# Grouped attention: four heads' values in one 512-column product, probabilities scaled on GpSimd

**Trace summary.** The page is one execution under the profiler, slowest core; times in us unless marked ns, Lnnn a source line. Parts: engine busy times, 40 slices in busy tenths (PEclk is TensorE's granted clock), DMA queues, the critical chain, the costliest instruction groups (busy, mean ns, idle before and its releaser), DMA issues. The chain is left out here.

```text
span 2108.5 us, 30129 instructions
## 1 busy us (share of the span) xinstructions
PE 1843.8 (87%) x10644; PEld 1284.0 (61%) x10644; DVE 1233.1 (58%) x2706; ACT 828.4 (39%) x1739; POOL 235.7 (11%) x270
## 2 busy tenths in 40 slices
PE   5899999989989998995678874589899899898999
PEld 3566647856865884783345552457657567476776
DVE  4443466547647654655767776876475565654443
ACT  2222263335326325333666664543243243432222
POOL 1111130002003002002100002700000000000221
PEclk9999999999999999997899996899999999998999
DMA  5300010000000000002010003020000000000000
GB/s 233 141 1 1 1 72 1 1 11 1 1 2 10 1 1 11 1 1 90 32 40 12 2 2 150 1 117 1 1 10 0 10 0 0 10 0 0 1 1 20
DMA packets 12498, 52.12 MB, mean 25 GB/s; under 512 B 1888, under 2 KB 3168, under 8 KB 9824
## 3 DMA queue, kind: packets, MB, share of 16 engines
q1 hardware_dynamic: 12384, 50.54, 6.3%
HBM read 49.49 MB, written 1.05 MB: 24 GB/s over the span
## 5 line engine op out<-in xcount | busy, mean ns | idle before, releaser
L676 ACT ACTIVATE l1x_shared<-l1x_ps_s,l1x_small 128x640 f32<-128x640 f32 (+1 forms) x128 | 120.0, 938 | 282.2 <-DVE l1x_small L523 282.2
L521 DVE TENSOR_REDUCE l1x_small<-l1x_ps_s 128x1 f32<-128x640 f32 (+1 forms) x128 | 114.0, 891 | 113.0 <-PE l1x_ps_s L733 113.0
L754 PE MATMUL l1x_ps_o<-l1x_v,l1x_shared 128*128 128x128 f32 x1408 | 178.5, 275 | 1.6 <-DVE l1x_shared L538 1.6
L676 ACT ACTIVATE l3x_shared<-l3x_masked,l3x_small 128x512 f32<-128x512 f32 x128 | 92.4, 722 | 200.9 <-DVE l3x_small L528 200.9
L754 PEld LDWEIGHTS l1x_ps_o<-l1x_v,l1x_shared 128*128 128x128 f32 x1408 | 167.3, 192 | 2.3 <-DVE l1x_shared L538 2.3
L754 PE MATMUL l3x_ps_o<-l3x_v,l3x_shared 128*128 128x128 f32 x1024 | 137.1, 277 | 3.2 <-DVE l3x_shared L538 3.2
L528 DVE CUSTOM_DVE_ANT_0 l3x_masked<-l3x_ps_s,weights 128x512 f32<-128x512 f32 x128 | 88.2, 691 | 83.5 <-PE l3x_ps_s L730 83.5
L730 PE MATMUL l1x_ps_s<-l1x_kT,l1x_qT 128*128 128x512 f32 x256 | 133.3, 603 | 0.0
L730 PE MATMUL l3x_ps_s<-l3x_kT,l3x_qT 128*128 128x512 f32 x256 | 132.6, 600 | 0.0
L754 PEld LDWEIGHTS l3x_ps_o<-l3x_v,l3x_shared 128*128 128x128 f32 x1024 | 125.2, 193 | 3.9 <-DVE l3x_shared L538 3.9
L1112 PE MATMUL l0f_ps_u<-weights,l0f_xnT 128*128 128x512 f32 (+1 forms) x320 | 126.4, 538 | 0.0
(11 more groups left out here) (410 smaller groups left out, 3680.1 us busy)
## 6 DMA issues: line engine op xcount, KB each, us to landing
weights<-in_ctxT SPq DMA_DIRECT2D x12, 512.0 KB, 4.1
weights<-in_l0f_d SPq DMA_DIRECT2D x1, 2176.0 KB, 22.9
weights<-in_l0f_g SPq DMA_DIRECT2D x1, 2112.0 KB, 15.6
weights<-in_l0f_u SPq DMA_DIRECT2D x1, 2112.0 KB, 19.9
l0x_ctxT<-in_ctxT SPq DMA_DIRECT2D x4, 512.0 KB, 9.7
l0x_ctx<-in_ctx SPq DMA_DIRECT2D x4, 512.0 KB, 10.4
weights<-in_l1x_wq SPq DMA_DIRECT2D x1, 2048.0 KB, 11.2
weights<-in_l1x_wo SPq DMA_DIRECT2D x1, 2048.0 KB, 15.6
```

Of the source, the lines that this page charges most:

```text
L521: c = link(nc.vector.tensor_reduce(negmax[:, u:u + 1], ps_s[:, u % 2, 0:keys(j)], AX_X, ALU.max, negate=True))
L676: nc.scalar.activation(probs[:, u % 2, 0:keys(j)], src, ACT.Exp, bias=negmax[:, u:u + 1], scale=query_rs(u) if rope else -1.0, accum_out=r ...
L754: last = nc.tensor.matmul(ps_o[:, h, :], probsT[:, u % 2, k, :], v[:, k, g * HD:(g + 1) * HD], start=(k == 0), stop=(k == n - 1))
```

**Timings so far.**

| | before |
|---|---|
| time, median of 3 runs | 2107.38 us (2107.01 to 2107.59) |
| profiled execution | 2110.24 us, span 2108.5 us |
| PE busy in the span | 1843.8 us, 87% |
| DVE, ACT, POOL busy | 58%, 39%, 11% |
| L3 attention, first turn, 1429.8 to 1518.5 us | PE busy 86.20 of 88.70 us, granted clock 1.00 |
| L3: L547 starts, first turn | 8 of them, 1439.5 to 1515.1 us: 10.8 us per group |
| L1: L547 starts, first turn, before 400 us | 5 of them, 336.1 to 394.0 us: 14.5 us per group |
| L3: two tiles in a row (L744 starts at 1448.71 and 1450.90) | 2.19 us |
| L1: transposes L744 of a tile, five or six of 128x128 | 0.72 or 0.82 us |
| L1: copy L538, DVE | 0.88 us median |
| residual add L577, DVE | 0.42 us |

**Reference program.**

```python
# _L3_xattn_ref
q = (hidden_states @ Wq + bq).reshape(b, s, NH, HD).transpose(0, 2, 1, 3)
k = (encoder_hidden_states @ Wk + bk).reshape(b, se, NKV, HD).transpose(0, 2, 1, 3)
v = (encoder_hidden_states @ Wv + bv).reshape(b, se, NKV, HD).transpose(0, 2, 1, 3)
k = jnp.repeat(k, GROUPS, axis=1)
v = jnp.repeat(v, GROUPS, axis=1)
q = _rmsnorm(q, qn_w)
k = _rmsnorm(k, kn_w)
scores = jnp.einsum('bhsd,bhed->bhse', q, k) * scale
scores = scores + attention_mask[:, None, :, :]
probs = jax.nn.softmax(scores.astype(jnp.float32), axis=-1).astype(q.dtype)
out = jnp.einsum('bhse,bhed->bhsd', probs, v)
out = out.transpose(0, 2, 1, 3).reshape(b, s, NH * HD)
return out @ Wo
```

**Modification.** The heads of a group get their transposed probabilities side by side in one buffer, [key, k, head, query]. The values become the stationary operand and four heads' probabilities the moving one, 512 columns wide, once per 128 keys; the product comes out as transposed heads, which ScalarE copies from PSUM directly. The transposes of heads and the division of heads fall away. Instead VectorE takes the reciprocal of each tile's row sums, and GpSimd multiplies the tile's probability row by it, and adds 0.0, ahead of the transposes. The matmuls of a group's values are spread over the four tiles that follow it, and the output product comes later. There are three probability buffers in place of two.

```diff
--- before.py
+++ after.py
@@ -375,16 +375,16 @@
         xn = sb("xn", [P, TB, D])
         xnT = sb("xnT", [P, C, S])
 
-        shared = sb("shared", [P, max(9 * GW, 4 * KT * P + 4 * GW)])
+        shared = sb("shared", [P, max(9 * GW, 3 * KT * P + 2 * KT * GW + 2 * GW)])
         raw = shared[:, 0:3 * GW].rearrange("p (s h d) -> p s h d", s=3, h=REP)
         squares = shared[:, 3 * GW:5 * GW].rearrange("p (s h d) -> p s h d", s=2, h=REP)
         unit = shared[:, 5 * GW:7 * GW].rearrange("p (s h d) -> p s h d", s=2, h=REP)
         turned = shared[:, 7 * GW:9 * GW].rearrange("p (s h d) -> p s h d", s=2, h=REP)
-        probs = shared[:, 0:2 * KT * P].rearrange("p (s m) -> p s m", s=2)
-        probsT = shared[:, 2 * KT * P:4 * KT * P].rearrange("p (s k q) -> p s k q", s=2, k=KT)
-        at = 4 * KT * P
-        heads = shared[:, at:at + 2 * GW].rearrange("p (s h d) -> p s h d", s=2, h=REP)
-        headsT = shared[:, at + 2 * GW:at + 4 * GW].rearrange("p (s h q) -> p s h q", s=2, h=REP)
+        probs = shared[:, 0:3 * KT * P].rearrange("p (s m) -> p s m", s=3)
+        at = 3 * KT * P
+        probsT = [shared[:, at + s * KT * GW:at + (s + 1) * KT * GW].rearrange("p (k h q) -> p k h q", k=KT, h=REP) for s in range(2)]
+        at += 2 * KT * GW
+        headsT = shared[:, at:at + 2 * GW].rearrange("p (s h q) -> p s h q", s=2, h=REP)
         kT = sb("kT", [P, NKV, KT * P])
         v = sb("v", [P, KT, NKV * HD])
         qT = sb("qT", [P, TB, NH, P])
@@ -393,22 +393,23 @@
         ss = sb("ss", [P, KT + NU, REP])
         rs = sb("rs", [P, KT + NU, REP])
         negmax = sb("negmax", [P, U])
+        NG = U // REP
         rsum, rinv = sb("rsum", [P, U]), sb("rinv", [P, U])
         ps_s = psum("ps_s", [P, 2, 1024])
         ps_t = psum("ps_t", [P, 1024])
-        ps_o = psum("ps_o", [P, REP, HD])
+        ps_o = psum("ps_o", [P, REP, P])
         ps_m = psum("ps_m", [P, 512])
...
@@ -532,20 +533,10 @@
                 g, j, h = tile(u)
                 n = keys(j) // P
                 dve.wait_ge(probsT_psum, u + 1)
-                if u >= 2:
-                    dve.wait_ge(av_done, u - 1)
+                if u >= 2 * REP:
+                    dve.wait_ge(av_done, u // REP - 1)
                 src = ps_t[:, 0:n * P] if rope else ps_t[:, u % 2 * 512:u % 2 * 512 + M]
-                nc.vector.tensor_copy(probsT[:, u % 2, 0:n, :].rearrange("p k q -> p (k q)"), src).then_inc(probsT_ready, 1)
-
-            def normalise_heads(n):
-                a, b = n * REP, (n + 1) * REP
-                dve.wait_ge(av_done, b)
-                c = link(nc.vector.reciprocal(rinv[:, a:b], rsum[:, a:b]))
-                dve.wait_ge(dve_chain, c)
-                if n >= 2:
-                    dve.wait_ge(headsT_psum, n - 1)
-                nc.vector.tensor_tensor(heads[:, n % 2], ps_o[:],
-                                                    rinv[:, a:b].unsqueeze(2).broadcast_to([P, REP, HD]), ALU.mult).then_inc(heads_ready, 1)
+                nc.vector.tensor_copy(probsT[u // REP % 2][:, 0:n, h, :], src.rearrange("p (k q) -> p k q", q=P)).then_inc(probsT_ready, 1)
 
             with nc.vector.Fori(0, B) as b:
                 chain[0] = 0
@@ -560,16 +551,16 @@
                         normalise(norm[i - 2])
...
-                for u in range(U + REP):
+                for u in range(U + 6):
+                    if 1 <= u <= U:
+                        dve.wait_ge(probs_ready, u)
+                        nc.vector.reciprocal(rinv[:, u - 1:u], rsum[:, u - 1:u]).then_inc(rinv_ready, 1)
                     if u < U:
                         maximum(u)
                     if 1 <= u <= U:
                         take_probsT(u - 1)
-                    n = (u - 5) // REP
-                    if u >= 5 and (u - 5) % REP == 0 and n < U // REP:
-                        normalise_heads(n)
-                    n = (u - 7) // REP
-                    if u >= 7 and (u - 7) % REP == 0:
+                    n = (u - 9) // REP
+                    if u >= 9 and (u - 9) % REP == 0:
                         dve.wait_ge(y_ready, n + 1)
                         row = resid[:, bass.ds(b * TB + n % TB, 1), :].rearrange("p a d -> p (a d)")
                         if n >= TB:
@@ -608,6 +599,11 @@
...
+                for u in range(U):
+                    g, j, h = tile(u)
+                    pool.wait_ge(rinv_ready, u + 1)
+                    row = probs[:, u % 3, 0:keys(j)]
+                    nc.gpsimd.tensor_scalar(row, row, rinv[:, u:u + 1], 0.0, ALU.mult, ALU.add).then_inc(probs_scaled, 1)
                 end_turn(pool, turn_passed, turn_go["pool"])
 
         @block.scalar
@@ -666,21 +662,21 @@
...
-                for u in range(U + REP):
+                for u in range(U + 5):
                     if u < U:
                         g, j, h = tile(u)
                         act.wait_ge(max_ready, u + 1)
-                        if u >= 2:
-                            act.wait_ge(probsT_psum, u - 1)
+                        if u >= 3:
+                            act.wait_ge(probsT_psum, u - 2)
                         src = ps_s[:, u % 2, 0:keys(j)] if rope else masked[:, u % 2]
-                        nc.scalar.activation(probs[:, u % 2, 0:keys(j)], src, ACT.Exp, bias=negmax[:, u:u + 1],
+                        nc.scalar.activation(probs[:, u % 3, 0:keys(j)], src, ACT.Exp, bias=negmax[:, u:u + 1],
                                                          scale=query_rs(u) if rope else -1.0, accum_out=rsum[:, u:u + 1]).then_inc(probs_ready, 1)
-                    n = (u - 6) // REP
-                    if u >= 6 and (u - 6) % REP == 0:
-                        act.wait_ge(headsT_psum, n + 1)
+                    n = (u - 8) // REP
+                    if u >= 8 and (u - 8) % REP == 0:
+                        act.wait_ge(av_done, n + 1)
                         if n >= 2:
                             act.wait_ge(y_ready, n - 1)
-                        nc.scalar.copy(headsT[:, n % 2].rearrange("p h q -> p (h q)"), ps_m[:]).then_inc(headsT_ready, 1)
+                        nc.scalar.copy(headsT[:, n % 2], ps_o[:]).then_inc(headsT_ready, 1)
                 end_turn(act, turn_passed, turn_go["act"])
 
         @block.tensor
@@ -735,36 +731,31 @@
 
             def transpose_probs(u):
                 g, j, h = tile(u)
-                pe.wait_ge(probs_ready, u + 1)
+                pe.wait_ge(probs_scaled, u + 1)
                 lag = 1 if rope else 2
                 if u >= lag:
                     pe.wait_ge(probsT_ready, u - lag + 1)
                 at = 0 if rope else u % 2 * 512
                 for k in range(keys(j) // P):
-                    last = nc.tensor.transpose(ps_t[:, at + k * P:at + (k + 1) * P], probs[:, u % 2, k * P:(k + 1) * P], ident[:])
+                    last = nc.tensor.transpose(ps_t[:, at + k * P:at + (k + 1) * P], probs[:, u % 3, k * P:(k + 1) * P], ident[:])
                 last.then_inc(probsT_psum, 1)
 
-            def values(u):
-                g, j, h = tile(u)
-                pe.wait_ge(probsT_ready, u + 1)
-                if h == 0 and u >= REP:
-                    pe.wait_ge(heads_ready, u // REP)
-                n = keys(j) // P
-                for k in range(n):
-                    last = nc.tensor.matmul(ps_o[:, h, :], probsT[:, u % 2, k, :], v[:, k, g * HD:(g + 1) * HD],
-                                            start=(k == 0), stop=(k == n - 1))
-                last.then_inc(av_done, 1)
-
-            def transpose_heads(n):
-                pe.wait_ge(heads_ready, n + 1)
+            def values(n, k):
+                g, j = n // TB, n % TB
+                last_k = keys(j) // P - 1
+                if k == 0:
+                    pe.wait_ge(probsT_ready, (n + 1) * REP)
+                    if n:
+                        pe.wait_ge(headsT_ready, n)
+                ins = nc.tensor.matmul(ps_o[:].rearrange("p h q -> p (h q)"), v[:, k, g * HD:(g + 1) * HD],
+                                       probsT[n % 2][:, k].rearrange("p h q -> p (h q)"), start=(k == 0), stop=(k == last_k))
+                if k == last_k:
+                    ins.then_inc(av_done, 1)
+
+            def output(n):
+                pe.wait_ge(headsT_ready, n + 1)
                 if n:
                     pe.wait_ge(y_added, n)
-                for h in range(REP):
-                    last = nc.tensor.transpose(ps_m[:, h * P:(h + 1) * P], heads[:, n % 2, h, :], ident[:])
-                last.then_inc(headsT_psum, 1)
-
-            def output(n):
-                pe.wait_ge(headsT_ready, n + 1)
                 g = n // TB
                 for h in range(REP):
                     last = nc.tensor.matmul(ps_m[:, 0:D], headsT[:, n % 2, h, :], wo[:, g * REP + h, :],
@@ -786,17 +777,18 @@
...
-                for u in range(U + REP):
+                for u in range(U + 6):
                     if 2 <= u < U:
                         scores(u)
+                    if u >= 9 and (u - 9) % REP == 0:
```

(21 more changed lines are left out.)

**Forecast.** The prediction took TensorE as the bound before and the loop through GpSimd and VectorE for three tiles of four after: L3 +61 us, L1 +13, together +74 and a little for longer drains, giving 2183 us, range 2140 to 2235.

**Outcome.** The edit cost 1.1% of the run time.

| | before | after |
|---|---|---|
| time, median | 2107.49 us (2107.01 to 2110.34, 4 runs) | 2130.25 us (2129.93 to 2132.95, 4 runs) |
| ratio | 1 | 1.0108 (95% interval 1.009 to 1.0126) |
| span of the profiled execution | 2108.5 us | 2131.1 us |
| L3, group to group | 10.96 us | 11.19 us |
| L1, group to group (mean of the two key lengths) | 14.48 us | 14.77 us |

What follows compares the result with a forecast made beforehand.

Steps and rivals of the forecast that it cites:

- Removing the heads' transposes and widening the values: TensorE, per group: four heads' transposes removed, 0.44 us, wide values 0.15 to 0.2 more; 0.6 us x 64 = 38 us gain.
- The loop: Scaling, transposes, copy, reciprocal, each tile waiting on the last: 2.8 us in L3 against 2.15 of TensorE work, 3.2 in L1.
- L1: L1 group: 3 x 3.2 + 0.4 + 4.8 = 14.8 to 14.9 us, 0.4 more, x 32 = +13.
- The pace of before: Kernel before, attentions: TensorE sets the pace, a group of four tiles taking 10.8 us in L3 and 14.5 in L1.
- The residual add ahead of the reciprocal: VectorE: makes one of the three loop-paced tiles of a group 0.42 us longer.
- The other side: GpSimd scales a row in well under half a microsecond, loop hides behind TensorE: near 2070 us; chance of faster 0.09.

**Why the time rose, and why the prediction was right in kind and wrong in size.**

**The main cause: a loop through four engine steps, one tile long.** The scaled row of a tile needs the reciprocal of that tile; on VectorE it stands behind the copy of the previous tile's transposes, which need that tile's scaled row. One turn of the loop takes 2.30 us in L3, where TensorE has 2.15 to 2.20 us of work for a tile, and 2.57 us where a residual add stands in between. With GpSimd doing the same multiplications, but by the row sums and without the wait for VectorE, which opens the loop, the group fell from 11.19 to 10.58 us in L3 and from 14.77 to 14.28 in L1, and the time from 1.0108 to 0.9898 of that of before (2130.25 to 2088.7 us). With the scaling left out altogether the groups took the same 10.58 and 14.28 us. With the scaling made twice the L3 loop grew by 0.67 us and the kernel took 2268.3 us. So in the steady groups it is the place of the scaling in the order that costs the time, not its work; the busy shares, with GpSimd at 20% of the span, would not say so. Outside the steady groups the work does cost: without it the kernel took 2069.42 us, 0.9808 of before, 19.3 us less than with it and no loop. In shares of the time before, the change thus took 1.9% off, the scaling as one more stage at the starts and ends of the turns put 0.9% back, and the loop 2.1% on top.

**Removing the heads' transposes and widening the values: right in direction, too large.** The prediction took 0.6 us per group off TensorE, 38 us in all. With the loop open the groups were shorter than before by 0.38 us in L3 (10.96 to 10.58) and by 0.20 in L1 (14.48 to 14.28), 19 us in all. Counted per group of L3 from start to start of TensorE's instructions, without the scaling against before, the heads' transposes gave the forecast 0.44 us and the wide values 0.17 (3.60 to 3.43). But 0.12 us are lost ahead of the output and 0.10 in it. The output now waits for ScalarE's copy of the heads: it starts 0.06 us after that copy ends (1442.29 + 0.56 = 1442.85, then 1442.91) and takes 1.84 us up to the next values instead of 1.74. In L1 this wait is 0.18 us, and the wide values gave only 0.03 (4.91 to 4.89). The prediction did not look for the wait. Why the eight matmuls of the output are 0.10 us slower was not tried.

**The loop: right in its members, too long by 0.5 us in L3.** The prediction put the kernel at 2183 us, 76 us more than before; it took 22.8 more. For one turn of the loop it gave transposes 0.60, copy 0.69, reciprocal 0.18, scaling 1.0 and handoffs 0.3, 2.8 us. The trace has durations of 0.66, 0.69, 0.15 and 0.69, which add up to 2.19, and 0.11 more for all handoffs, 2.30 us. Three loops in a group at 0.5 us too much are 1.5 us x 32 = 48 us: the loop's length is the step that failed, by two terms. The scaling took 0.69 us where 1.0 was put, and the handoffs 0.11 where 0.3 was put, a figure that no row of the trace gave. The scaling could have been read. The estimate went by the means of two groups of multiply-and-adds on GpSimd, 0.82 us for 256 columns and 1.35 for 1024. Asked line by line, the trace of the kernel before gives for two groups of these lines (minimum, median, maximum, ns; the 0.82 is the mean of L1393's other group, in L2, at 485, 614 and 1560):

```profile
L1393 POOL TENSOR_SCALAR l1f_xn<-l1f_xn,l1f_small x8: 483/614/1563, 989.3 to 995.1; 128x256 f32<-128x256 f32 x8
```

```profile
L1418 POOL TENSOR_SCALAR l1f_rounded<-l1f_hh,l1f_small x4: 1122/1335/1615, 1027.1 to 1037.1; 128x1024 f32<-128x1024 f32 x4
```

The line through the minima, 483 ns and 1122 ns, gives 0.83 ns per column and 696 ns for 512 columns; measured were 692. The means held instructions up to three times as long. The two longest of 256 columns, 1441 and 1563 ns, ran while VectorE worked on multiply-and-adds of 2048 columns (L1246, L1329); that these stretched them was not tried. In the attentions nothing stretched the scaling: over 128 instructions of L3 it took 692 to 697 ns. The durations for 512 and 768 columns are 692 and 906 ns, so 0.84 ns per column. The Trainium skill, page "GPSIMD Engine Reference", section "3.1 Elementwise — side-by-side cycle accounting", states 1.03 cycles per element for bodies of at most two operations; at the page's 1.2 GHz that is, as an estimate, 0.86 ns, and the trace agrees with its 0.84 ns.

**L1: right by two errors.** The prediction had 14.8 to 14.9 us per group, three loops of 3.2, 0.4 for the residual add and 4.8 for the tile with the output, and the trace has 14.77. The match is luck. The transposes of one steady group of 768 keys start like this in the kernel after:

```profile
367.73 0.82 PE L740 MATMUL l1x_ps_t<-ident,l1x_shared 128*128 128x128 f32 x6
...
371.00 0.88 PE L740 MATMUL l1x_ps_t<-ident,l1x_shared 128*128 128x128 f32 x6 [0.19 <-POOL l1x_shared L606]
...
373.99 0.87 PE L740 MATMUL l1x_ps_t<-ident,l1x_shared 128*128 128x128 f32 x6
...
376.98 0.87 PE L740 MATMUL l1x_ps_t<-ident,l1x_shared 128*128 128x128 f32 x6
```

The next group's begin at 382.34. The loops of 3.2 us were too long: the trace has 2.99 for 768 keys, and 2.65 for 640 keys in the first tiles of the layer. In the steady groups of 640 keys the loop does not even set the pace except behind the output: the starts lie 2.92, 3.51, 2.81 and 5.69 us apart, and 2.60, 3.45, 2.81 and 5.69 in the kernel that scales by the row sums without the wait. Against that, the prediction spread the values evenly over the four tiles. The kernel gives the tile with the output two of the five or six products, so that one took 5.35 to 5.69 us instead of 4.8.

**The pace of before was read 0.16 us too short in L3.** The 10.8 us per group were the mean of seven intervals of which the last, at the end of a turn, is only 9.86 us; the steady pitch is 10.96. The prediction's own terms, four tiles of 2.19, 0.44 for the heads' transposes and 1.74 for the output, add up to 10.94. The loss per group is thus 0.23 us in L3 and 0.29 in L1, 16.6 us if all 64 groups had the steady pitch, of 22.6 in the spans. The layers do not share it like that. From TensorE's first instruction to its last, L1 took 6.0 us more (698.8 to 704.8) and L3 12.3 more (539.5 to 551.8), so the starts and ends of turns gave some 3 us back in L1 and cost some 5 in L3; why was not taken apart. Another 2.8 us appear before L1 begins, where the change does nothing.

**The residual add ahead of the reciprocal: right, and worth as much as the whole loss.** The prediction gave it 0.42 us per group, and the interval with it is 0.27 us longer than the others in L3 (2.57 against 2.30). Moving it behind the reciprocal shortened the group by 0.33 us in both layers and brought the kernel to 2106.17 us, 0.9979 of before.

**The other side.** The prediction named a scaling of well under half a microsecond as the way to about 2070 us. The kernel reached 2069.42 us with no scaling at all; with the scaling outside the loop, at its full 0.69 us, it took 2088.7. That the first number is so near to 2070 is partly luck: the forecast took 38 us from the steady groups, and they gave 19 of the 41.5 us by which this kernel is faster than the one before, at 2110.95 us beside it. The other half lies outside them.

**What to carry to other kernels.**

Before a step is moved to an idle engine, follow its operand back until the chain meets the step itself, one tile earlier, and add up that loop: if it is longer than the bottleneck engine's work for a tile, it sets the pace, however idle the engines in it are. In program order a short instruction inherits every wait of the one ahead of it, so its place can matter more than its duration: here the order of one 0.41 us addition on VectorE was worth 1.3% of the kernel. Take the duration of a future instruction from the shortest ones on record (the minimum, or a line through two minima), not from the mean of a group whose minimum and maximum lie far apart; here the first gave 0.70 us and the second 1.0, and 0.69 was measured.

**What the runs showed of the hardware.**

- Handoffs between engines were shorter than taken. In one loop of L3 the gaps from the end of one instruction to the start of the next were 0.06 us (GpSimd to TensorE), 0.03 (TensorE to VectorE) and 0.10 (VectorE to GpSimd). On VectorE itself the reciprocal started 0.61 us after a copy of 0.69 had started, 0.08 before that copy ended by the profile. The sum is the 0.11 us between 2.19 and 2.30.
- GpSimd's multiply-and-add with one tensor read ran beside VectorE's copies without either growing. In the changed kernel the loop keeps the scaling and the copy of L3 apart; in the one that scales by the row sums without waiting, 92 of the 128 copies overlap a scaling and took 690 to 693 ns, where the kernel without the scaling has 691 on average, and the scaling took 692 ns in both kernels that have it.
- Four float32 products 128 columns wide cost TensorE nearly what one of 512 columns costs: in L3 0.89 us of values per tile before, two wide instructions 0.85 to 0.86 us with the loop open. The number of value instructions fell to a quarter (1024 to 256 in L3, 1408 to 352 in L1), the time for them per group by 5% in L3 (3.60 to 3.43 us, the scaling left out) and by 0.6% in L1 (4.91 to 4.89).
